# Silu of the experts as x/2 (1 + tanh(x/2)), split between ScalarE and VectorE

### Which function is being tuned?

```python
def _L0_ffn_ref(x, router_w, w1, w2, w3):      # after a layernorm; 8 experts, FF = 128, top 2
    top_scores, selected = jax.lax.top_k(x_flat @ router_w.T, 2)
    top_scores = jax.nn.softmax(top_scores, axis=-1)
    ...
    x1 = jax.lax.ragged_dot(xb, w1b, gs)       # bfloat16
    x3 = jax.lax.ragged_dot(xb, w3b, gs)
    h = jax.nn.silu(x1) * x3
    routed = jax.lax.ragged_dot(h, w2b, gs)
    weighted = routed * scores_sorted[:, None]
h = h + _L0_attn_ref(_layernorm(h))            # softmax(x^T x) over 512 positions, width 256
h = h + _L0_ffn_ref(_layernorm(h), ...)
```

### What was edited?

ScalarE writes tanh(x/2) in place of silu(x). VectorE adds 1 to it and multiplies with x, read again from the PSUM bank, before the four products of gate, silu and w3 product; it waits on its own semaphore for that result. The factor 1/2 goes into the gate: the sum 1 + exp(gap) is doubled before its reciprocal. The small Exp at the end of each step on ScalarE (`warm_exp`) is taken out.

```diff
--- before.py
+++ after.py
@@ -549,6 +549,7 @@
     gap_ready = sem("gap_ready")
     gap_exp_ready = sem("gap_exp_ready")
     up_ready = sem("up_ready")
+    tanh_ready = sem("tanh_ready")
     silu_ready = sem("silu_ready")
     hidden_ready = sem("hidden_ready")
     hidden_turned = sem("hidden_turned")
@@ -850,7 +851,7 @@
 
                 def silu(c, half):
                     act.wait_ge(up_ready, 4 * u + 2 * c + half + 1)
-                    S.activation(W["silu"][:, half, :], F[2 * half][:], ACT.Silu).then_inc(silu_ready, 1)
+                    S.activation(W["silu"][:, half, :], F[2 * half][:], ACT.Tanh, scale=0.5).then_inc(tanh_ready, 1)
 
                 def keep_h(c):
 
@@ -876,10 +877,6 @@
                     S.activation(W["xt_lo"][:], A[1][:].bitcast(F16).rearrange("j (c k n) -> j c k n", c=HC, k=LC),
                                  ACT.Copy).then_inc(xt_lo_ready, 1)
 
-                def warm_exp():
-
-                    S.activation(W["warm"][:], T["minus_half"][:], ACT.Exp)
-
                 if t is not None:
                     exp(0)
                     exp(1)
@@ -915,7 +912,6 @@
                     copy_xt_lo()
                 if t is not None:
                     normalise(1, t, 1, row(t, 1), "y_hi", y_hi_ready)
-                    warm_exp()
 
             run(act, step)
 
@@ -981,7 +977,7 @@
                 def gate():
 
                     dve.wait_ge(gap_exp_ready, u + 1)
-                    gates.step(V.tensor_scalar(W["weight"][:, 0, :], W["gap_exp"][:], 1.0, None, ALU.add))
+                    gates.step(V.tensor_scalar(W["weight"][:, 0, :], W["gap_exp"][:], 1.0, 2.0, ALU.add, ALU.mult))
                     gates.step(V.reciprocal(W["weight"][:, 0, :], W["weight"][:, 0, :]))
                     gates.step(V.tensor_tensor(W["weight"][:, 1, :], W["weight"][:, 0, :], W["gap_exp"][:], ALU.mult))
                     for c in range(HC):
@@ -992,7 +988,11 @@
                     gates.step(V.tensor_tensor(W["gates"][:], W["picked"][:, 0, :, :], W["picked"][:, 1, :, :], ALU.add))
 
                 def hidden(b, c, half):
+                    dve.wait_ge(tanh_ready, 4 * b + 2 * c + half + 1)
+                    V.scalar_tensor_tensor(out=W["silu"][:, half, :], in0=W["silu"][:, half, :], scalar=1.0,
+                                           in1=F[2 * half][:], op0=ALU.add, op1=ALU.mult).then_inc(silu_ready, 1)
                     dve.wait_ge(silu_ready, 4 * b + 2 * c + half + 1)
+                    dve.sem_inc(dve_held, 1)
                     for e in range(HALF):
                         last = V.scalar_tensor_tensor(
                             out=W["hidden"][:, c, half * HALF + e, :], in0=F[2 * half + 1][:, e * P:(e + 1) * P],
@@ -1157,7 +1157,7 @@
                 "row_inv": ([P, LC], F32), "logits": ([P, HC, E], F32), "top": ([P, HC, 8], F32),
                 "index": ([P, HC, 8], U32), "index_f": ([P, HC, 2], F32), "gap": ([P, HC], F32),
                 "gap_exp": ([P, HC], F32), "weight": ([P, 2, HC], F32), "picked": ([P, 2, HC, E], F32),
-                "gates": ([P, HC, E], F32), "warm": ([P, 1], F32),
+                "gates": ([P, HC, E], F32),
             })
             W["rows"] = T["h_t"][:].rearrange("p b m h -> p b (m h)").rearrange("p b (c l) -> p b c l", c=HC)
             tower(nc, D, T, W, PS, sem, out)
```

### What did one profiled run look like?

One profiled execution on the slowest core, in us unless ns is written; L12 is line 12 of the kernel. 1 busy time (PEld: TensorE's weight loads), 2 busy tenths in 40 slices (PEclk: granted clock), 3 DMA queues, 4 the chain that ended last, 5 costly groups with the idle time before them and its releaser, 6 DMA issues.

```text
span 1160.1 us, 22865 instructions
## 1 busy us (share of the span) xinstructions
PE 1003.7 (87%) x6818; PEld 605.1 (52%) x6912; DVE 962.6 (83%) x2359; ACT 725.8 (63%) x1191; POOL 428.8 (37%) x618
## 2 busy tenths in 40 slices
PE   0006888867899999999999999999999999999997
PEld 0006777753455555555555555555555555555553
DVE  8999999964788888888888888888888888888875
ACT  6404555545666767767666676777677677676653
POOL 1675555556333333333333333333333333333321
PEclk9999999988999999999999999999999999999999
DMA  1001111119001000000000011000010000000001
GB/s 33 0 0 46 53 54 53 53 41 118 19 38 47 36 36 36 36 36 36 36 36 36 36 51 48 36 36 36 36 45 36 36 36 36 36 36 36 36 19 46
DMA packets 34417, 45.19 MB, mean 39 GB/s; under 512 B 12640, under 2 KB 22240, under 8 KB 34400
## 3 DMA queue, kind: packets, MB, share of 16 engines
q1 hardware_dynamic: 24912, 41.84, 9.9%
q0 software_dynamic: 9488, 3.15, 2.5%
HBM read 15.09 MB, written 16.78 MB: 27 GB/s over the span
## 4 chain that ended last, share of the span: by engine, by line
PE 54%; ACT 7%; issue 7%; DVE 6%; POOL 3%; POOLq 0%; ACTq 0%; DVEq 0%
PE bank L64 12%; PE bank L756 10%; PE bank L702 5%; PE bank L777 5%; PE bank L703 5%; PE bank L704 5%; PE bank L668 4%; PE bank L669 4%; PE bank L670 4%; ACT yt L843 3%; ACT x_hi L866 2%; DVE stats L937 2%; ACT p_hi L848 2%; POOL scale L625 2%; PE bank L740 1%
## 5 line engine op out<-in xcount | busy, mean ns | idle before, releaser
L756 PE MATMUL bank<-up,yt 128*128 128x512 bf16 x961 | 232.9, 379 | 3.4
L623 POOL TENSOR_SCALAR scale<-moments 128x1 f32<-128x1 f32 x128 | 28.3, 221 | 521.6 <-DVE moments L940 518.8
L490 PE MATMUL mix<-p,q 128*128 128x128 f32 x512 | 106.1, 289 | 118.7 <-DVE q L447 118.4
L756 PEld LDWEIGHTS bank<-up,yt 128*128 128x128 f16 x1024 | 98.8, 98 | 99.9 <-DVE hidden L997 0.6
L490 PEld LDWEIGHTS mix<-p,q 128*128 128x128 f32 x512 | 78.5, 193 | 129.0 <-issue 126.9
L997 DVE SCALAR_TENSOR_TENSOR hidden<-bank,gates,silu 128x128 bf16<-128x128 f32 x512 | 140.6, 343 | 1.6 <-ACT silu L853 1.5
L848 ACT ACTIVATE p_hi<-bank 128x512 f16<-128x512 f32 x128 | 76.1, 594 | 83.3 <-PE bank L64 79.2
L777 PE MATMUL bank<-down,hidden_t 128*128 128x512 bf16 x481 | 114.6, 379 | 3.4 <-DVE hidden_t L1005 1.7
L853 ACT ACTIVATE silu<-bank 128x512 f32<-128x512 f32 x128 | 76.3, 596 | 56.0 <-PE bank L756 55.7
L957 DVE TENSOR_TENSOR p_lo<-bank,p_hi 128x512 f16<-128x512 f32 x128 | 88.2, 689 | 18.0 <-ACT p_hi L848 16.8
L702 PE MATMUL bank<-p_hi,xt_hi 128*128 128x512 f16 x256 | 98.3, 384 | 2.6 <-ACT x_hi L866 0.5
(11 more groups left out here) (152 smaller groups left out, 2247.4 us busy)
## 6 DMA issues: line engine op xcount, KB each, us to landing
out<-h_t SPq DMA_DIRECT2D x64, 256.0 KB, 2.0
h<-h_t SPq DMA_DIRECT2D x31, 512.0 KB, 2.9
c<-in_c SPq DMA_DIRECT2D x128, 64.0 KB, 2.2
up<-in_w POOLq DMA_DIRECT2D x16, 128.0 KB, 4.1
down<-in_w POOLq DMA_DIRECT2D x1, 1024.0 KB, 10.6
h_t<-in_log_dt SPq DMA_DIRECT2D x1, 128.0 KB, 2.9
h_t<-in_w_imag SPq DMA_DIRECT2D x2, 64.0 KB, 2.5
h_t<-in_log_w_real SPq DMA_DIRECT2D x2, 64.0 KB, 2.3
```

The source lines that it names most:

```text
L490: last = nc.tensor.matmul(PS[2 * p + s][:, h * P:(h + 1) * P], W[term][s][:, h, :, :].rearrange("p a1 a0 -> p (a1 a0)"), W["p"][p][:, :, s ...
L756: last = mm(F[2 * half + w][:], W["yt"][:, c, 0, k, :], W["up"][:, k, half, w, :], start=(k == 0), stop=(k == LC - 1))
```

### How fast was the old version?

| | |
|---|---|
| median of 3 runs | 1164.48 us (1164.06 to 1164.56) |
| the profiled execution | 1161.91 us, its span 1160.1 us |
| TensorE matmul busy | 1003.7 us (87%) |
| VectorE busy | 962.6 us (83%) |
| ScalarE busy | 725.8 us (63%) |
| GpSimd busy | 428.8 us (37%) |

### What did the forecast say?

TensorE was taken to bound the kernel tightly. The second pair's 1.66 us less about 0.15, with 0.1 from the first, made some 1.6 us per step, times 30 to 31 steps 48 us: 1212 us, range 1188 to 1230.

### Did it help?

The kernel now needs 4.2% more time.

The changed kernel takes 1214.16 us (median of 4 runs, 1211.15 to 1214.9) against 1164.27 us (median of 4 runs of the kernel before): 1.0424 times the time before, 95% interval 1.0406 to 1.0443, so 50 us slower. The profiled execution took 1213.63 us, its span is 1211.8 us.

What follows compares the result with a forecast made beforehand.

Steps and rivals of the forecast that it cites:

- TensorE bounds the loop, tightly: In the batch loop TensorE is busy 237 of 240 us, VectorE 199, ScalarE 168; VectorE idles about 4.7 us per step.
- The price of one added instruction: On VectorE, 0.69 us for a 128x512 product plus 0.15 us waiting for its own result: about 0.83 us, 3.3 per step.
- Position, not the sum of the work, decides: Where the four added VectorE instructions stand sets the loss: two ahead of the context's first add, two before the division.
- Shared work: Rival in the runs with one pair: VectorE's total work decides, so either pair costs half of the 50 us, 1189 us.
- The first pair: Two products ahead of the context's first add: VectorE's 1.70 us wait swallows their 1.66; later bank hand-over perhaps 0.1 us.
- The second pair: Two products between the context's add at 722.57 and the division at 730.03: 1.66 us less about 0.15 reaches the end.
- the allowance of 0.15 us for small waits: Between the context's add and the division, small VectorE waits take about 0.15 us off the second pair's 1.66 us.
- The removed table loads give almost nothing: Two ScalarE loads per step, 1.28 us each: the division also awaits VectorE's copy; silu's load precedes a wait for moments.
- Neither rival: Rivals in the runs: loads on the path, ScalarE's part alone 1125 us; removal hiding product cost, products alone 1225 or more.

### Why the prediction of 1212 us was close, and which terms were off

The main cause of the measured 50 us is this: VectorE got four more instructions of about 0.68 us per step, and two of them stand in a stretch of its list that TensorE waits for. Put alone into the kernel before, with ScalarE left as it was, such instructions gave 1214.4 us, as slow as the whole change (1214.2). That the forecast of 1212 us came so near is in part luck: two of its terms were off by about 0.2 us per step, in opposite directions.

**TensorE bounds the loop, tightly.** Right. It was busy 237 of 240 us before and 227 after, at a granted clock of 1.00, its 2.4 GHz level, in both windows. The lost time is waits for VectorE: from 600 to 1080 us its busy time fell by 20.9 us (473.86 to 452.96), and two waits that the kernel before did not list, for VectorE's copy of yt and for the hidden products, come to 17.9 and 3.2 us.

**The price of one added instruction, 0.83 us.** Right. The product takes 0.68 us, and the hidden products, which wait for its result, start 0.84 us after its start. An instruction that need not wait starts 0.60 us after the start of the one before (with ScalarE's part alone the copy of yt starts at 729.52 and the reciprocal behind it at 730.12). On the duration the Trainium skill, page "VectorE: DVE Perf Modes", section "The TRN2 errata — SBUF-src ops pay a fixed extra latency per instruction", gives (N + 151) / 0.96 ns for an fp32 tensor_tensor, 691 ns for N = 512. The tensor_tensor of 128x512 in this trace, which reads one operand from PSUM, takes 689 ns, and the added scalar_tensor_tensor 679 ns.

**Position, not the sum of the work, decides.** Right. With the first chunk's pair alone the kernel took 1173.7 us, with the second chunk's pair alone 1201.1, from 1163.4. Shared work would have given 1189 both times. The page "Perfetto Trace Analysis" of the Trainium skill, section "Identifying the Most-Contended Engine", calls the engine with the highest occupancy the most contended one. Of TensorE's matmuls and VectorE that is TensorE in both runs here, at 235 and 227 us of 240 against 208 and 201. Which of VectorE's instructions cost is another question, and VectorE's busy time does not answer it: it was 208 us of 240 in the faster run and 201 in the slower one, the same 24.0 us per step. TensorE's waits for VectorE did answer it.

**The first pair, foreseen at 0.1 us per step.** Too small: the step grew by 0.31 us (27.39 to 27.70). That VectorE's wait of 1.70 us for the second context swallows the pair was right, for the wait fell to 0.4 us. What was mis-sized is the bank. In the timeline of the kernel before, TensorE needs it for the second chunk's expert matmuls at 717.95, and the hidden products of the first half, begun at 716.28 and 1.12 us long in a group of four, left it at about 717.40. There was some 0.5 us of slack, and the product takes 0.84, which leaves 0.3 us; in the changed kernel TensorE lost 0.36 us at this place. The arithmetic was open in the timeline before; the 0.1 was a guess in its place. With this pair alone TensorE's waits for hidden appear, and it costs 10.3 us.

**The second pair, foreseen at 1.5 us per step.** Somewhat too large: with this pair alone the step grew by 1.27 us (27.39 to 28.67) and the kernel by 37.7 us. The term that failed is the allowance of 0.15 us for small waits that vanish on the way to the division. Two instructions of 0.84 us are 1.68 us, and the division came only 1.27 us later after the add of the second context (7.46 us before, 8.73 with this pair), so 0.41 us of waits had vanished. VectorE's copy of yt ahead of it came 1.46 us later (6.49 and 7.95 us), so 0.22 of them lie before that copy; the other 0.19 lie between the copy and the division (0.97 us from start to start before, 0.78 after), where VectorE had waited for the exponential: ScalarE handed its sum over at 729.80, and the reciprocal that needs it started at 729.83. The transposes behind the division then followed its end by 0.05 us (before 0.06), as foreseen. What the forecast did not see is a second wait of TensorE, just ahead of that one: the transposes of y_hi wait for the copy of yt, and they show the longest idle time, 1.1 us. There TensorE had 0.20 us in hand (0.35 us between the copy's end and the transposes before, 0.15 where TensorE is held), and 1.46 less 0.20 is 1.26. Both ways give the measured size, and no run shows which of them would have held TensorE alone. The two misses, 0.2 us up and 0.2 down, cancelled, and so the total of 1.6 us per step was met (1.61).

**The removed table loads give almost nothing.** Right. With ScalarE's part alone, the tanh without VectorE's product, the kernel took 0.9989 times its time (0.9979 to 0.9998), about 1 us less for some 80 us of ScalarE's work; the step became 0.08 us shorter. The exponential then starts 1.5 us ahead of VectorE's copy, but the division can only follow that copy in VectorE's list, and TensorE, full at 237 of 240 us, came to its transposes hardly sooner: it now starts them 0.20 us after the division's end instead of 0.06. The load ahead of the silu was followed, as foreseen, by a wait for VectorE's moments; in the changed kernel that wait of ScalarE has grown from 0.32 to 1.26 us. With the loads on the path ScalarE's part alone should have ended near 1125 us, and it took 1162.4; had their removal hidden part of the products' cost, the products alone should have taken 1225 us or more, and they took 1214.4. Neither rival holds beyond the 0.06 to 0.08 us per step by which the steps differ. The section "Table sets: the hidden batching unit" of the page "ScalarE: Activation LUTs" of the Trainium skill lists tanh with exp in one set. The trace agrees: with Tanh three loads are left, where Silu between the Exps had 66. Its section "What ACT_TABLE_LOAD costs" puts a switch at about 2.66 us, of which 1283 ns are the load itself and the rest a drain. The load of 1283 ns is in the trace; of the drain nothing is seen (idle before the 32 loads at the silu 0.6 us in all, and after a load that ended at 728.92 the next instruction started at 728.93), and where the loads lie off the path the difference has no effect.

The two pairs alone sum to 48.0 us, the whole change is 50 us. Their steps grew by 0.31 and 1.27 us, together 1.58 against 1.61; the rest is within what the intervals allow and was not traced further.

### What carries over to other kernels?

Work moved from an engine with room to another engine with room is priced by where it lands in that engine's list: go from the new instruction to the next thing that the bounding engine waits for, and subtract the slack found on the way, for each instruction by itself. Look for every hand-over behind it, a bank given back as well as a result, and compute its slack from the timeline; a wait of zero in the rows is not yet a slack of zero. A table load that ends as some other wait ends is worth next to nothing, however often it occurs: here 0.08 us per step for two loads of 1.28 us.

### What did the runs show of the hardware?

A wait for VectorE's own last result costs more than the 0.15 us in its bracket. Behind an instruction of 0.68 us, the one that waits for its result starts 0.84 us after its start, and one that does not wait starts after 0.60 us, which is before the first has ended. The difference is 0.24 us. In the four products of a step this is 4 x 0.24, about 1 us of the 3.4; no run here took it out.
